# One-core graph attention layer on Trainium2: the order of the work ahead of the edge loop, and the queues and engines that carry it

**Profiler page.** The page is one execution under the profiler, slowest core; times in us unless marked ns, Lnnn a source line. Parts: engine busy times, 40 slices in busy tenths (PEclk is TensorE's granted clock), DMA queues, the critical chain, the costliest instruction groups (busy, mean ns, idle before and its releaser), DMA issues. The chain is left out here.

```text
span 2077.1 us, 43849 instructions
## 1 busy us (share of the span) xinstructions
PE 1741.7 (84%) x9468; PEld 1299.4 (63%) x9469; DVE 1697.9 (82%) x3223; ACT 1221.2 (59%) x4681; POOL 1060.5 (51%) x1138
## 2 busy tenths in 40 slices
PE   4888578887878888788888888888887699999998
PEld 2444356665656655566666666666665488888886
DVE  3674599999999989999999999999998466666664
ACT  2555067777767767676776767767777333333332
POOL 5444566666656656566665656656662122222221
PEclk9999689999999999999998989989999899999999
DMA  6113787777768777677776877777784000100000
GB/s 192 73 76 88 199 239 216 228 227 208 236 205 226 222 206 227 206 227 213 216 226 206 236 206 232 229 205 227 220 224 148 21 30 30 30 30 30 30 30 26
DMA packets 210473, 340.12 MB, mean 164 GB/s; under 512 B 32960, under 2 KB 146880, under 8 KB 210320
## 3 DMA queue, kind: packets, MB, share of 16 engines
q0 software_dynamic: 70960, 235.73, 38.5%
q1 hardware_dynamic: 139360, 102.97, 17.4%
HBM read 317.56 MB, written 21.02 MB: 163 GB/s over the span
## 5 line engine op out<-in xcount | busy, mean ns | idle before, releaser
L637 POOL DMA_INDIRECT sb_r_ring<-kv_table,sb_index x880 | 856.5, 973 | 496.5 <-issue 250.8
L683 ACT ACTIVATE sb_r_ring<-sb_r_ring,sb_r_tmp 128x33 f32<-128x33 f32 x3520 | 787.5, 310 | 0.3
L933 PE MATMUL ps<-sb_r_ring,sb_r_tmp 128*128 128x264 f32 x1760 | 527.7, 426 | 28.4 <-ACT sb_r_ring L683 17.5
L897 PE MATMUL ps<-sb_r_q,sb_r_tmp 128*128 x2640 | 370.8, 295 | 35.3 <-issue 16.8
L683 ACT ACTIVATE sb_r_tmp<-ps 1x256 f32<-1x256 f32 (+1 forms) x385 | 175.3, 455 | 363.8 <-PE ps L909 216.2
L933 PEld LDWEIGHTS ps<-sb_r_ring,sb_r_tmp 128*128 128x128 f32 x1760 | 321.3, 203 | 76.5 <-issue 27.2
L897 PEld LDWEIGHTS ps<-sb_r_q,sb_r_tmp 128*128 128x128 bf16 x2640 | 268.1, 105 | 130.4 <-issue 73.0
L1254 DVE TENSOR_TENSOR sb_r_ring<-sb_r_ring,ps 128x1024 f32<-128x1024 f32 x220 | 266.3, 1210 | 25.8 <-issue 13.0
L824 ACT ACTIVATE sb_r_ring<-ps,sb_cols 128x256 f32<-128x256 f32 x200 | 94.8, 474 | 306.8 <-PE ps L1042 306.8
L1244 DVE TENSOR_TENSOR sb_r_ring<-sb_r_ring,ps 128x1024 f32<-128x1024 f32 x220 | 266.2, 1210 | 7.5 <-DMA sb_r_ring<-kv_table,sb_index 6.3
L1262 DVE TENSOR_REDUCE sb_r_tmp<-sb_r_ring 128x32 f32<-128x1024 f32 x220 | 265.1, 1205 | 0.0
(11 more groups left out here) (141 smaller groups left out, 1838.3 us busy)
## 6 DMA issues: line engine op xcount, KB each, us to landing
sb_r_tmp<-rel_table SPq DMA_DIRECT2D x220, 128.0 KB
sb_r_tmp<-in_ef SPq DMA_DIRECT2D x440, 64.0 KB
sb_r_ring<-kv_table,sb_index POOLq DMA_INDIRECT x880
kv_table<-sb_r_ring SPq DMA_DIRECT2D x50, 260.0 KB, 2.1
sb_r_tmp<-flag_table SPq DMA_DIRECT2D x55, 128.0 KB
sb_r_ring<-in_x SPq DMA_DIRECT2D x5, 1280.0 KB, 12.6
sb_r_ring<-in_x SPq DMA_DIRECT2D x25, 256.0 KB, 2.7
out<-sb_r_ring SPq DMA_DIRECT2D x25, 256.0 KB, 2.1
```

Source lines behind the costliest of these rows:

```text
L637: pool.indirect_dma_start(out=ring[:, c % RING, a, :], out_offset=None, in_=kv_table, in_offset=bass.IndirectOffsetOnAxis(ap=index[:, c // ...
L683: return nc.scalar.activation(out, in_, ACT.Copy, **kw)
L897: last = mm(queries_ps(c)[:, a, :], hotT[:, c % RING, a, :], part_of(blocks[c % 2 * GROUP_ITEMS + a // HALVES], part), start=(part == 0), ...
L933: last = mm(bank(6 + i, ROW), hot32[:, c % 2, a, :], ring[:, c % RING, a, D:KV], start=(half == 0), stop=(half == HALVES - 1))
```

**Starting point.**

| what | before |
|---|---|
| time, median of 3 | 2071.12 us (2070.76 to 2072.95) |
| the profiled execution's own time | 2078.91 us |
| its span | 2077.1 us, mean granted TensorE clock 0.935 |
| PE busy | 1741.7 us (84%) |
| DVE busy | 1697.9 us (82%) |
| ACT busy | 1221.2 us (59%) |
| POOL busy | 1060.5 us (51%) |

**Computes.**

```python
xn = layernorm(x, ln1_g, ln1_b)
q, k, v = xn @ Wq + bq, xn @ Wk + bk, xn @ Wv + bv        # 8 heads of 32
ep = edge_attr_64 @ We + be
scores = einsum('ehd,ehd->eh', q[dst], k[src] + ep) * DH**-0.5 * edge_weight
attn = segment_softmax(scores, dst)
x1 = x + alpha * (segment_sum(attn * v[src], dst) @ Wo + bo)
y = x1 + beta * (gelu(layernorm(x1, ln2_g, ln2_b) @ W1 + b1) @ W2 + b2)
out = layernorm(x + y)
```

**Modification.** The loads of the weights and biases are issued from ACT's queue rather than behind the loads of x on SyncE's (SP). DVE takes the statistics of the first pair before it counts items, and the count's matmuls on PE move behind the first projection. The 14 gathers of POOL are spread one to a pair, behind pairs 1 to 14, and the work on tables becomes 13 parts, one behind each pair from pair 9 on, in code that is unrolled over the pairs. ACT places a tile's transpose ahead of the second part of q. The two transposes of tables go between projections, two small ones for the sums are added (which are then stored in rows of 128), and the flag table is stored in seven pieces between the stores of k and v. SP issues the loads of the first two groups of the edge loop, and DVE makes their indices and one-hots, before the gate. The core of the diff:

```diff
@@ -478,20 +472,18 @@
                     sp.dma_start(kv_rows[ds(2 * it + u, 1), :, :].rearrange("t p d -> (t p) d"),
                                  kv[:, u, :]).then_inc(s_kv_out[u], 16)
-            with sp.Fori(0, MAIN + 2) as it:
+            with sp.Fori(0, TURN + 4) as it:
                 store_kv(it)
             sp.wait_ge(s_tables, 2)
-            sp.dma_start(flag_table.rearrange("(m p) n -> p m n", p=P), flags_out[:, :, :]).then_inc(s_tables_out, 16)
             sp.dma_start(rel_table.rearrange("(m p) n -> p m n", p=P), rel_out[:, :, :]).then_inc(s_tables_out, 16)
-            for way in range(2):
-                sp.dma_start(sum_table[way].rearrange("(m p) -> p m", p=P), sums_out[:, :, way],
-                             allow_slow_non_contiguous=True).then_inc(s_tables_out, 16)
-            with sp.Fori(MAIN + 2, PAIRS) as it:
-                store_kv(it)
-            for u in range(2):
-                sp.wait_ge(s_kv_out[u], 16 * PAIRS)
-            sp.wait_ge(s_tables_out, 64)
-            gate(sp, 0)
+            for p in range(TURN + 4, PAIRS):
+                store_kv(p)
+                for m in range(2 * (p - TURN - 4), min(2 * (p - TURN - 3), CCH)):
+                    sp.dma_start(flag_table[m * P:(m + 1) * P, :], flags_out[:, m, :]).then_inc(s_tables_out, 16)
+                if p == PAIRS - 2:
+                    sp.wait_ge(s_sum_rows, 2)
+                    sp.dma_start(sum_table.rearrange("w (m p) -> m w p", p=P), sum_rows[0:CCH, :, :])\
+                        .then_inc(s_tables_out, 16)
             tiles = {}
...
-            walk(sp, group)
+            sp.wait_ge(s_tidx, 2)
+            sp.wait_ge(s_item, 2)
+            sp.wait_ge(s_tables_out, 16 * (CCH + 2))
+            for c in range(2):
+                group(0, c)
+            for u in range(2):
+                sp.wait_ge(s_kv_out[u], 16 * PAIRS)
+            gate(sp, 0)
+            walk(sp, group, 2)
...
@@ -613,12 +610,20 @@
             with pool.Fori(0, AHEAD) as p:
                 root(p)
-            tile_rows(0, g_row, "int_rows")
-            tile_rows(1, g_w, "w_rows")
-            with pool.Fori(0, MAIN) as p:
+            def pair_and_root(p):
                 remainders(2 * p, 0)
                 root(p + AHEAD)
                 remainders(2 * p + 1, 1)
+
+            pair_and_root(0)
+            for m in range(CCH):
+                pair_and_root(1 + m)
+                tile_rows(0, g_row, "int_rows", m)
+            for m in range(CCH):
+                pair_and_root(1 + CCH + m)
+                tile_rows(1, g_w, "w_rows", m)
+            with pool.Fori(1 + 2 * CCH, MAIN) as p:
+                pair_and_root(p)
             with pool.Fori(MAIN, PAIRS) as p:
                 for u in range(2):
                     remainders(2 * p + u, u)
...
+            def load(dst, src):
+                act.dma_start(dst, src).then_inc(s_load, 16)
+
+            load(cols[:, 0:4 * DC + FC], A["cols"])
+            load(w_qkv[:, :, 0:D], A["Wq"].rearrange("(c p) n -> p c n", p=P))
+            load(w_qkv[:, :, D:2 * D], A["Wk"].rearrange("(c p) n -> p c n", p=P))
+            load(w_qkv[:, :, 2 * D:3 * D], A["Wv"].rearrange("(c p) n -> p c n", p=P))
+            load(b_qkv[:, :], A["b_qkv"].partition_broadcast(P))
+            load(be_row[:, :], A["be"].partition_broadcast(P))
+            load(alpha, A["alpha"].partition_broadcast(P))
+            load(beta, A["beta"].partition_broadcast(P))
+            act.wait_ge(s_const, CONSTS)
+            nc.scalar.activation(warm[:, :], ones[:, 0:1], ACT.Identity)
-            act.wait_ge(s_load, 16 * LOADS)
...
+            act.wait_ge(s_load, 16 * LOADS)
             place_xT(0, 0, True)
             place_xT(1, 1, True)
             with act.Fori(0, PAIRS - 1) as it:
                 for u in range(2):
                     normalise(2 * it + 2 + u, u, it + 1)
                     part1(2 * it + u, u)
+                    place_xT(2 * it + 2 + u, u)
                     part2(2 * it + u, u)
-                    place_xT(2 * it + 2 + u, u)
             for u in range(2):
                 part1(NTILES - 2 + u, u)
                 part2(NTILES - 2 + u, u)
...
-            with pe.Fori(0, PAIRS - 1) as it:
-                transpose_x(2 * it + 2, 0)
-                project(2 * it + 1, 1)
-                transpose_x(2 * it + 3, 1)
-                project(2 * it + 2, 0)
+            pe.wait_ge(s_past, 1)
+            for m in range(CCH):
+                mm(bank(6, 1, m), past[0:NEDGE, m * P:(m + 1) * P], ones[0:NEDGE, 0:1], start=True, stop=True)
+            mm(bank(7, ITEMS), ones[0:NEDGE, :], past[0:NEDGE, 0:COLS:HALVES], start=True, stop=True)\
+                .then_inc(s_item_ps, 1)
+
+            def project_pairs(first, end):
+                with pe.Fori(first, end) as it:
+                    transpose_x(2 * it + 2, 0)
+                    project(2 * it + 1, 1)
+                    transpose_x(2 * it + 3, 1)
+                    project(2 * it + 2, 0)
+
+            project_pairs(0, TURN)
+            pe.wait_ge(s_tidx, 2)
+            pe.wait_ge(s_derived, 1)
+            for m in range(CCH):
+                last = tr(bank(6, P, m * P), src_f[:, m, :], ident[:, :])
+            last.then_inc(s_rows_T, 1)
+            project_pairs(TURN, TURN + 2)
+            pe.wait_ge(s_derived, 2)
+            pe.wait_ge(s_item, 1)
+            for m in range(CCH):
+                last = tr(bank(6, P, m * P), g_w[:, m, :], ident[:, :])
+            last.then_inc(s_rows_T, 1)
+            project_pairs(TURN + 2, TURN + 4)
+            pe.wait_ge(s_derived, 3)
+            pe.wait_ge(s_item, 2)
+            for way in range(2):
+                last = tr(bank(6, P, way * P)[0:CCH, :], sums_out[:, way, :], ident[:, :])
+            last.then_inc(s_rows_T, 1)
+            project_pairs(TURN + 4, PAIRS - 1)
             project(NTILES - 1, 1)
-
-            pe.wait_ge(s_tidx, 2)
-            for n, rows in enumerate((src_f, g_w)):
-                pe.wait_ge(s_derived, n + 1)
-                for m in range(CCH):
-                    at = (6 - n % 2 * 6) * 512 + m * P
-                    last = tr(ps[:, at:at + P], rows[:, m, :], ident[:, :])
-                last.then_inc(s_rows_T, 1)
             gate(pe, 0)
...
-            dve.wait_ge(s_x[0], 16)
-            dve.wait_ge(s_x[1], 16)
+            def x_loaded(p):
+
+                for i in range(5):
+                    if cut[i] // 2 == p:
+                        dve.wait_ge(s_x[i], 16)
+
+            x_loaded(0)
-            with dve.Fori(1, AHEAD) as p:
+            dve.wait_ge(s_ends_ps, 1)
+            step(v.tensor_tensor(ends[0:NEDGE, :], bank(6)[0:NEDGE, 0:1], bcol[0:NEDGE, :], ALU.add))
+            v.tensor_scalar(past[0:NEDGE, 0:COLS].rearrange("p (i h) -> p i h", h=HALVES),
+                            item_col[0:NEDGE, :].unsqueeze(2).to_broadcast([NEDGE, ITEMS, HALVES]),
+                            ends[0:NEDGE, 0:1], None, ALU.is_gt).then_inc(s_past, 1)
+            for p in range(1, AHEAD):
+                x_loaded(p)
+                shift_x(p - 1)
-                shift_x(p - 1)
-
-            dve.wait_ge(s_item_ps, 1)
-            step(v.tensor_copy(b7[:, :], bank(6, CCH)))
-            step(v.scalar_tensor_tensor(slot_col[:, :], b7[:, :], -float(HALVES), slot_col[:, :], ALU.mult, ALU.add))
-            v.tensor_copy(tile_index[:, :], slot_col[:, :]).then_inc(s_index_t, 1)
-            v.tensor_scalar(b128[:, :], b7[:, :], float(P), None, ALU.mult)
-            v.tensor_copy(block_f[:, :], bank(7, ITEMS)).then_inc(s_tidx, 1)
-            dve.wait_ge(s_tidx, 1)
-            v.tensor_copy(block_row[0:1, :], block_f[0:1, :])
-            v.memset(keep[:, 0:1], 0.0)
-            v.tensor_tensor(keep[:, 1:ITEMS], block_f[:, 1:ITEMS], block_f[:, 0:ITEMS - 1], ALU.is_equal)
-            v.tensor_tensor(tile_row[0:1, :], item_col[0:1, :], block_f[0:1, :], ALU.subtract).then_inc(s_tidx, 1)
+            def item_rows(part):
+                if part == 0:
+                    dve.wait_ge(s_item_ps, 1)
+                    step(v.tensor_copy(b7[:, :], bank(6, CCH)))
+                    step(v.scalar_tensor_tensor(slot_col[:, :], b7[:, :], -float(HALVES), slot_col[:, :],
+                                                ALU.mult, ALU.add))
+                    v.tensor_copy(tile_index[:, :], slot_col[:, :]).then_inc(s_index_t, 1)
+                    v.tensor_scalar(b128[:, :], b7[:, :], float(P), None, ALU.mult)
+                    v.tensor_copy(block_f[:, :], bank(7, ITEMS)).then_inc(s_tidx, 1)
+                if part == 1:
+                    dve.wait_ge(s_tidx, 1)
+                    v.tensor_copy(block_row[0:1, :], block_f[0:1, :])
+                    v.memset(keep[:, 0:1], 0.0)
+                    v.tensor_tensor(keep[:, 1:ITEMS], block_f[:, 1:ITEMS], block_f[:, 0:ITEMS - 1], ALU.is_equal)
+                if part == 2:
```

(143 more changed lines are left out.)

**After the run.** Change in run time: -0.63%.

The changed kernel takes 2059.91 us (median of 4, 2058.97 to 2063.05) against 2071.77 us of the kernel before in the same rounds: a ratio of 0.9937 with a 95% interval of 0.9918 to 0.9956, 11.9 us where 39 were forecast. In later rounds it was 2059.59 against 2072.96 us, 0.9932 (0.9914 to 0.9950). The profiled execution took 2059.13 us.

A forecast was written before the change was run, and what follows sets the result against it. The prediction took TensorE to bound the preparation where nothing else holds it, a microsecond saved there being one at the end. Start 4 + pace 32 + hand-over 3 = 39 us; 2071 - 39 = 2032 us, range 2016 to 2048.

The forecast's parts named there:

- start: Beginning of the preparation: gathers spread over pairs leave ScalarE's 8.45 us wait, about 5 us of counting is exposed; 4 us gained.
- pace: Third tile's restart to last projection's end: transpose ahead of q's second part, 3.05 to 2.80 us; 32 of 44 us back.
- hand-over: Preparation to edge loop: index, one-hots and first loads ready before the gate, first gather spared 2.98 us wait; 3 us.
- Finer parts fit DVE's slack: Within the pace: DVE's coarse table parts, the rest of 44 us after 12 and 8, fit its slack better when finer.
- the new meetings of TensorE and DVE: Slower case: three new meetings and unrolled code stall tiles like coarse parts, 5 us counting exposed; about 2076 us, chance 0.03.
- The stores: Within the pace, the preparation's wait behind the table stores: about 8 us of the 44 us.
- The count of items: At the start, now behind the first projection: 3.14 us and two wider matmuls, about 5 us estimated.
- The other queue: At the start: the weights' loads on another queue bring a little, included in the 4 us gained.

**Why the prediction was wrong: right direction, a third of the size.**

The forecast was 2032 us, 39 us less: 4 at the start, 32 in the pace of the 50 tiles, 3 at the hand-over to the edge loop. Measured were 11.9 us less. The gain has two main causes. VectorE (DVE) no longer waits 11 us behind the table stores: with the stores put back in one piece ahead of the last stores of k and v the time rose from 0.9932 or 0.9937 of the kernel before to 0.9965, about 6 us, and in its trace the tiles took 9.3 us more. And the six coarse table parts no longer stop TensorE, which waited 2.3 to 3.2 us behind each: from the fourth tile's transpose to the last tile's it took 161.6 us before and 149.4 after, 12.2 us less, although the tiles between such stops came no faster. This is read from the traces; no run put the coarse parts back. The main causes of the shortfall are a gate that the change itself delays and a pace that GpSimd (POOL) came to hold. By the traces, at the first gather of the edge loop:

| step | forecast | between the traces |
|---|---|---|
| start, to the fourth tile's transpose (44.56, now 43.37 us) | 4 us | 1.2 us |
| from there to the last projection's end (176.2, now 154.9 us) | 32 us | 21.2 us |
| from there to the first gather (4.8, now 11.1 us) | 3 us | -6.3 us |
| sum | 39 us | 16.1 us |

A second trace of the changed kernel gives 2.9, 21.2 and -6.3 us, 17.8 in sum.

1. *The hand-over was read from the wrong wait; this is the step with the wrong sign.* The prediction took DVE's index to be what the first gather waited for, and counted 3 us for having it ready. But the change also put DVE's one-hots and SyncE's first loads ahead of the gate that lets POOL start, and those one-hots wait for loads of tables which were stored only just before. POOL's first gather then waited 9.33 us for DVE at the gate. With DVE's and SyncE's arrival at the gate moved ahead of that work the gather started 4.2 us after the last bias addition instead of 10.25, and the kernel took 2050.98 us, 0.9890 of the kernel before (0.9864 to 0.9915), some 9 us less than with the work ahead of it. The diff and the lines of the gate were on the page; who arrives last at it was not asked.

2. *The pace: the mechanism was real, but the freed time was given to POOL's gathers.* The forecast was that ScalarE, placing each transpose ahead of its second part of q, would take its wait off the tile and bring 3.05 us to 2.80. With the gathers taken off POOL (fixed rows loaded by SyncE instead), pairs without table work did run at 2.80 us a tile; no run undid that order alone. In the changed kernel they ran at 3.07 us (6.14 a pair), as slow as before, because one gather of 1.03 us in each of 14 pairs fills POOL, whose chain of two remainders for each tile, with ScalarE's answer between them, then sets the pace. The prediction counted POOL's wait at the start as saved, and did not charge the gathers where they went. Their price, from the fourth tile to the last projection, was 5.3 us (149.6 us without them, 154.9 with them).

3. *"Finer parts fit DVE's slack" held in part, and failed through POOL.* Cut in 13, the table parts no longer stop TensorE for up to 3.2 us at a time, and its granted clock no longer falls to 0.50 (1.2 GHz) behind such a stop, as it did from 96 to 99 us before; the new meetings of TensorE and DVE cost a single wait of 0.9 us. But with most table parts left out the same stretch fell from 154.9 to 149.0 us, and the time from 2059.59 to 2052.67 us. DVE had the time; POOL lost it. A part of 1.08 us (128x896, two inputs in SBUF) stretched a POOL remainder of 0.67 us to 1.47 us, and in a pair that POOL already filled this went straight to the next tile: 3.97 us. The Trainium skill states in "SBUF — State Buffer", section "Who interferes with whom", that a DVE instruction with two inputs in SBUF contends with a GpSimd instruction that reads SBUF, since its second input comes through a read interface that the two engines share, and that the shared pair is an exclusive lock. The traces roughly agree: 1.47 us is the 0.94 us that the part still had to run when the remainder began, plus 0.53 us, somewhat less than the remainder's own 0.67.

4. *The stores were priced about rightly.* About 8 us were forecast for k and v waiting behind the table stores; putting them back cost 9.3 us in the tiles of the trace and about 6 us of the time. In the trace of the kernel before the two stores of sums, 3.5 KB each, took 13.6 us to land, the flags, 896 KB, 4.4 us. The Trainium skill says in "DMA: Bandwidth & Descriptors", section "Rules for kernel authors", that a transfer whose last dimension is not contiguous becomes one descriptor per element. The two landing times fit that.

5. *The start gained less than forecast.* The count of items cost 2.7 us on TensorE, not 5. But the last weight, still on SyncE behind x, kept the first transpose at 29.94 us (29.67 before), and the count stood before the second projection: 1.2 us gained instead of 4. The other queue brought nothing here: while ScalarE's queue carried eight loads, SyncE took 18.1 us to issue the five loads of x instead of 11.6, and that last weight landed at 29.9 us instead of 27.6.

What stays open: 16.1 us at the first gather stand against 11.9 us in the medians. The ratio's interval (0.9918 to 0.9956) spans 9 to 17 us. The traces show no time given back by the edge loop: from the first to the last of its 220 reductions it took 1352.9 us before and 1346.8 and 1349.4 us in two traces after. But the traced execution of the kernel before took 2078.91 us, some 7 above its median, and there is only the one, so the difference is not settled.

**What to carry to other kernels.**

Work put "ahead of the gate" is on the path of every engine that the gate releases: let an engine arrive first, and preload behind the gate, unless the preload waits for nothing. Before spreading work over a loop, add up the loop's time on the engine that receives it, waits for other engines' answers included; a gap on the engine that waits is no slack on the one it waits for. And count GpSimd as busy while DVE runs wide operations on two SBUF inputs beside it, as the 128x896 ones here.

**What was not expected of the hardware.**

The interference goes both ways. DVE's addition on 128x2 elements takes 0.17 us alone, but in the trace of the changed kernel's pairs up to 0.75 us; beside a GpSimd gather it ended as that did:

```profile
104.31 1.02 POOL L592 DMA_INDIRECT sb_r_tmp<-in_w_rows,sb_tile_index  x1 [0.16 <-issue]
...
104.74 0.64 DVE L1137 TENSOR_SCALAR sb_r_ring<-sb_mom_a 128x2 f32<-128x2 f32 x1
```

The gather's issue ran from 104.31 to 105.33 us, the addition from 104.74 to 105.38 us. In each of the 11 pairs from 53 to 120 us the two ends lie within 0.06 us. And with fixed rows in place of the gathered ones, the same number of gathers in the edge loop took some 54 us longer: the loop's time depends on which edges it works on; why was not tried.
